# Numerators of a linear-attention kernel as 64x64 tiles, moved to the next batch's query phase

### What does this kernel compute?

```
x = x + layernorm(attn(layernorm(x)))          # x: (8, 512, 128)
x = x + layernorm(ffn(layernorm(x)))

attn(x):                                       # per head h, D = 64
    q = elu(x @ Wq) + 1;  k = elu(x @ Wk) + 1;  v = x @ Wv;  g = sigmoid(x @ Wg + bg)
    kv = einsum('bhnd,bhne->bhde', k, v);  k_sum = k.sum(tokens)
    z = 1 / clip(einsum('bhnd,bhd->bhn', q, k_sum), 1e-6)
    out = einsum('bhnd,bhde->bhne', q * D**-0.5, kv) * z[..., None] * g
    return merge_heads(out) @ Wo

ffn(x):
    dx = x - x_prev;  xr = x_prev + mu_r * dx;  xk = x_prev + mu_k * dx
    return sigmoid(xr @ W_r.T) * (square(relu(xk @ W_k.T)) @ W_v.T)
```

### What was edited?

A numerator group now covers four heads (two chunks): four 64x64 matmuls, one in each quarter of the array, write two banks, and `kv` holds only the 64x64 blocks. The heads of a chunk are paired anew (`head_of`), and the columns of Wq are permuted to match. The program of a batch has three phases: the K phase broadcasts z of b-1 and gates it in place, the Q phase makes the numerators and six eighths of the output projection of b-1, the gate phase the remaining two. The two groups of denominators become one, and so do the two of k-transpose-v. Q and K projections use two banks instead of four (K already did, except for the first batch), the gate projection three. The transposed x has two buffers, and its transposition for the next batch comes before the last gate projection. The tails of older batches move: the attention norm is applied in the next K phase, the feed-forward products run in the Q phase, the mix transposes and their statistics in the gate phase. `num_begun` is a semaphore that is only counted up. The core of the diff:

```diff
+def head_of(j, s):
+
+
+    return 4 * (j // 2) + j % 2 + 2 * s
+
...
+        def kbank(b, i):
+
+            return ybank[i % 4] if isinstance(b, int) and b == 0 else ybank[i % 2]
 
...
 
             def ktv(b, half):
...
-                    for head in range(2):
-                        h = 2 * pair + head
-                        at = KVW * (pair % PAIRS)
-                        mm = pe.matmul(abank[half][D * head:D * head + D, at:at + KVW],
+                for j in range(PAIRS * half, PAIRS * half + PAIRS):
+                    for s in range(2):
+                        h = head_of(j, s)
+                        at = KVW * (j % PAIRS)
+                        mm = pe.matmul(abank[half][D * s:D * s + D, at:at + KVW],
                                        ktx[:, D * h:D * h + D], wv_aug[:, h, :], start=True, stop=True,
-                                       tile_position=(0, D * head), skip_group_check=True)
+                                       tile_position=(0, D * s), skip_group_check=True)
                 mm.then_inc(ktv_ready, 1)
 
-            def project_q(b, c):
+            def project_q(b, par, c):
                 if c < 2:
                     need(pe, k_ready, b, NK, NK - 1 + c)
+                else:
+                    need(pe, q_ready, b, NC, c - 1)
+                cols = slice(P * c, P * c + P)
+                split_matmul(ybank[c % 2][:, :], w_hi["q"][:, cols], w_lo["q"][:, cols],
+                             xt_hi[par][:, :], xt_lo[par][:, :]).then_inc(yq_ready, 1)
+
+            def project_g(b, par, c):
+                if c < 2:
+                    need(pe, q_ready, b, NC, NC - 1 + c)
                 elif c == 2:
-                    need(pe, gz_ready, b, NC, 0)
-                elif c == 3:
                     need(pe, o_ready, b, NC, 0)
                 else:
-                    need(pe, q_ready, b, NC, c + 1 - YB)
+                    need(pe, th_ready, b, NC, (1, 2, 3, 5, 6)[c - 3])
                 cols = slice(P * c, P * c + P)
-                split_matmul(ybank[c % YB][:, :], w_hi["q"][:, cols], w_lo["q"][:, cols],
-                             xt_hi[:, :], xt_lo[:, :]).then_inc(yq_ready, 1)
-
-            def project_g(b, c):
-                if c < YB:
-                    need(pe, q_ready, b, NC, c + NC + 1 - YB)
-                else:
-                    need(pe, th_ready, b, NC, c + 1 - YB)
-                cols = slice(P * c, P * c + P)
-                split_matmul(ybank[c % YB][:, :], w_hi["g"][:, cols], w_lo["g"][:, cols],
-                             xt_hi[:, :], xt_lo[:, :]).then_inc(yg_ready, 1)
-
-            def denominators(b, half):
-
-                need(pe, ksum_ready, b, 2, half + 1)
-                need(pe, q_ready, b, NC, 4 * half + 4)
-                if half == 0:
-                    need(pe, at_ready, b, 1, 0)
-                for j in range(4):
-                    c = 4 * half + j
-                    mm = pe.matmul(dbank[DW * j:DW * j + DW, :], ksum_w[:, c, :], q[:, c, :],
-                                   start=half == 0, stop=half == 1, tile_position=(0, DW * j),
-                                   skip_group_check=True)
-                if half == 1:
...
-            def broadcast_z(b, c):
+                split_matmul(gbank[c][:, :], w_hi["g"][:, cols], w_lo["g"][:, cols],
+                             xt_hi[par][:, :], xt_lo[par][:, :]).then_inc(yg_ready, 1)
+
+            def denominators(b):
+
+                need(pe, ksum_ready, b, 2, 2)
+                need(pe, q_ready, b, NC, NC)
+                need(pe, o_ready, b, NC, -1)
+                for half in range(2):
+                    for j in range(4):
+                        c = 4 * half + j
+                        mm = pe.matmul(ybank[2][DW * j:DW * j + DW, :], ksum_w[:, c, :], q[:, c, :],
+                                       start=half == 0, stop=half == 1, tile_position=(0, DW * j),
+                                       skip_group_check=True)
+                mm.then_inc(den_ready, 1)
+
+            def transpose_den(b):
+                need(pe, den_out, b, 1, 1)
+                transposes(ybank[2], lambda t: den[:, P * t:P * t + P]).then_inc(den_tr, 1)
+
+            def transpose_z(b):
+                need(pe, zt_ready, b, 2, 2)
+                transposes(ybank[2], lambda t: zt[:, t, :, :]).then_inc(z_tr, 1)
+
+            def broadcast_z(b, c, banks):
                 if c == 0:
                     need(pe, z_ready, b, 1, 1)
-                    need(pe, kv_ready, b, 4, 2)
-                elif c == 1:
-                    need(pe, th_ready, b, NC, NC - 1)
-                else:
-
-                    need(pe, gz_ready, b, NC, c - 1 if spare(b, 2) else c)
...
-
-            def numerator(b, c):
-                if c == 0:
-                    need(pe, kv_ready, b, 4, 4)
                 elif c == 1:
                     need(pe, th_ready, b, NC, NC)
                 else:
-                    need(pe, o_ready, b, NC, c - 1 if spare(b, 2) else c)
-                pe.matmul(numbank(b, c)[:, :], kv[:, c, :], q[:, c, :], start=True, stop=True).then_inc(num_ready, 1)
+                    need(pe, gz_ready, b, NC, c - 1)
+                pe.matmul(banks[c % 2][:, :], sel[:, c, :], z[:, :], start=True, stop=True).then_inc(zb_ready, 1)
+
+            def numerators(b, p, banks):
+                if not isinstance(b, int):
+                    pe.sem_inc(num_begun, 1)
+                for row in range(2):
+                    for col in range(2):
+                        j = 2 * p + col
+                        rows = slice(D * row, D * row + D)
+                        mm = pe.matmul(banks[row][D * col:D * col + D, :], kv[rows, j, :], q[rows, j, :],
+                                       start=True, stop=True, tile_position=(D * row, D * col),
+                                       skip_group_check=True)
+                mm.then_inc(num_ready, 1)
...
-            def outputs_and_k(b, main, one, two):
-
+                transposes(sbank, lambda t: mix_t[:, P * t:P * t + P]).then_inc(mix_tr, 1)
+
+            def k_phase(b, par, one, two):
                 for i in range(NK):
-                    if one and i == 0:
-
-                        for c in range(2):
-                            broadcast_z(b - 1, c)
-                            numerator(b - 1, c)
-                    if one and i > 1:
-                        broadcast_z(b - 1, i)
-                        numerator(b - 1, i)
-                    if main:
-                        project_k(b, i)
-                    if main and i >= A_LAG:
+                    if one:
+                        broadcast_z(b - 1, i, ybank[2:4])
+                    project_k(b, par, i)
+                    if i >= A_LAG:
                         add_ktx(b, i - A_LAG)
-                    if one and i >= WO_LAG:
-                        project_out(b - 1, i - WO_LAG)
-
-                    if two and i == 1:
-                        tail_x2(b - 2, b if main else b - 1)
-                    if two and i == 4:
-                        tail_r(b - 2)
-                    if two and i == 5:
-                        tail_k(b - 2)
                     if two and i == 6:
-                        tail_v(b - 2)
-                    if not main and i == NK - 1:
-                        project_out(b - 1, NC - WO_LAG)
-                    if two and i == NK - 1:
-                        tail_mix(b - 2)
-
-            def q_and_gate(b, one, ahead):
-
+                        tail_x2(b - 2)
+
+            def q_phase(b, par, one, two):
                 first = isinstance(b, int) and b == 0
                 if first:
-                    pe.wait_ge(w_hi_ready, 1)
+                    pe.wait_ge(w_hi_ready, 2)
                     pe.wait_ge(w_lo_ready, 1)
+                for p in range(QUADS):
+                    if one:
+                        if p == 0:
+                            need(pe, gz_ready, b - 1, NC, NC)
+                            need(pe, kv_ready, b - 1, 2, 2)
+                        else:
+                            need(pe, o_ready, b - 1, NC, 2 * p)
+                        numerators(b - 1, p, ybank[2:4])
+                    for c in (2 * p, 2 * p + 1):
+                        project_q(b, par, c)
+                        if c < A_LAG:
+                            add_ktx(b, NK - A_LAG + c)
+                        if c == 4:
+                            if first:
+                                pe.wait_ge(wv_ready, 2)
+                            ktv(b, 0)
+                            ktv(b, 1)
+                    if one and p > 0:
+                        project_out(b - 1, 2 * p - 2)
+                        project_out(b - 1, 2 * p - 1)
+                    if two and p == 0:
+                        tail_r(b - 2)
+                    if two and p == 1:
+                        tail_k(b - 2)
+                    if two and p == 2:
+                        tail_v(b - 2)
+
```

(257 more changed lines are left out.)

316 lines of the change are left out of this document (152 added, 164 removed).

### What does the profiler show before the change?

The page is one execution under the profiler, slowest core; times in us unless marked ns, Lnnn a source line. Parts: engine busy times, 40 slices in busy tenths (PEclk is TensorE's granted clock), DMA queues, the critical chain, the costliest instruction groups (busy, mean ns, idle before and its releaser), DMA issues.

```text
span 413.2 us, 6852 instructions
## 1 busy us (share of the span) xinstructions
PE 377.8 (91%) x1785; PEld 255.8 (62%) x1785; DVE 320.2 (77%) x811; ACT 270.7 (66%) x488; POOL 240.3 (58%) x196
## 2 busy tenths in 40 slices
PE   1569999999999999999999999999999999999633
PEld 0346667766676666766676666757676667655322
DVE  3689486877788886977788886987798875787684
ACT  2575776578747876678747876678657975674412
POOL 1384089327972498437962598338952698237431
PEclk9999999999999999999999999999999999999956
DMA  8960100010001000020001000010000000010000
GB/s 217 241 140 5 49 0 2 1 49 5 0 2 52 25 0 0 0 76 0 0 0 51 25 0 0 23 53 0 0 0 25 25 1 0 28 27 0 1 26 26
DMA packets 16024, 12.15 MB, mean 29 GB/s; under 512 B 1035, under 2 KB 14859, under 8 KB 16004
## 3 DMA queue, kind: packets, MB, share of 16 engines
q1 hardware_dynamic: 15714, 11.18, 10.4%
q10 hardware_dynamic: 292, 0.77, 0.7%
HBM read 9.85 MB, written 2.10 MB: 29 GB/s over the span
## 4 chain that ended last, share of the span: by engine, by line
PE 85%; DVE 7%; issue 2%; DMA 2%; POOL 1%; ACT 1%; SPq 0%; POOLq 0%; ACTq 0%; DVEq 0%
PE bank L278 19%; PE bank L280 17%; PE bank L279 17%; PE bank L394 13%; PE bank L370 4%; PE bank L385 3%; PE bank L284 3%; PE bank L335 2%; DMA gate_out<-in_L_attn_Wk_dram 2%; PE bank L437 1%; PE bank L441 1%; PE bank L432 1%; PE bank L548 1%; DVE tail L938 1%; PE bank L415 1%
## 5 line engine op out<-in xcount | busy, mean ns | idle before, releaser
L1136 POOL TENSOR_TENSOR k_lo<-kq,k_hi 128x512 fp32r<-128x512 f32 x64 | 92.3, 1443 | 9.9 <-ACT k_hi L595 9.9
L1142 POOL TENSOR_TENSOR o_lo<-gate_out,o_hi 128x512 fp32r<-128x512 f32 x64 | 82.3, 1287 | 20.8 <-ACT o_hi L629 20.8
L1125 POOL TENSOR_TENSOR rstd<-mv,power 128x4 f32<-128x4 f32 x29 | 29.3, 1011 | 64.6 <-DVE mv L803 64.6
L603 ACT ACTIVATE e<-bank,minus 128x512 f32<-128x512 f32 x64 | 43.3, 691 | 33.8 <-PE bank L280 32.9
L394 PE MATMUL bank<-kq,kv 128*128 128x512 f32 x128 | 65.3, 591 | 0.0
L877 DVE SCALAR_TENSOR_TENSOR gz<-gate_out,bank 128x512 f32<-128x512 f32 x64 | 43.7, 683 | 24.2 <-PE bank L385 23.7
L831 DVE SCALAR_TENSOR_TENSOR kq<-e,bank 128x512 f32<-128x512 f32 x64 | 43.8, 684 | 21.6 <-ACT e L589 21.1
L589 ACT ACTIVATE e<-bank,minus 128x512 f32<-128x512 f32 x64 | 42.9, 679 | 22.5 <-PE bank L280 22.4
L837 DVE SCALAR_TENSOR_TENSOR kq<-e,bank 128x512 f32<-128x512 f32 x64 | 43.7, 685 | 11.2 <-ACT e L603 10.6
L595 ACT ACTIVATE k_hi<-kq 128x512 fp32r<-128x512 f32 x64 | 40.4, 631 | 17.2 <-DVE kq L831 16.4
L629 ACT ACTIVATE o_hi<-gate_out 128x512 fp32r<-128x512 f32 x64 | 39.9, 623 | 17.5 <-DVE gate_out L883 17.4
(11 more groups left out here) (135 smaller groups left out, 844.1 us busy)
## 6 DMA issues: line engine op xcount, KB each, us to landing
x_in<-in_L_attn_x_dram SPq DMA_DIRECT2D x8, 256.0 KB, 2.9
x_res<-in_L_attn_x_dram SPq DMA_DIRECT2D x8, 256.0 KB, 2.7
out_dram<-y_out SPq DMA_DIRECT2D x7, 256.0 KB, 2.4
cst<-in_consts_dram ACTq DMA_DIRECT2D x1, 656.0 KB, 9.7
gz<-in_L_attn_Wo_dram SPq DMA_DIRECT2D x1, 512.0 KB, 17.2
tail<-in_L_attn_Wk_dram SPq DMA_DIRECT2D x1, 448.0 KB, 4.6
gate_out<-in_L_attn_Wk_dram SPq DMA_DIRECT2D x1, 448.0 KB, 6.4
tail<-in_L_attn_Wq_dram SPq DMA_DIRECT2D x1, 448.0 KB, 9.4
```

The costliest lines, as they stand in the source:

```text
L603: act.activation(e[:, c % RING, :], ybank[c % YB][:, :], ACT.Exp, bias=minus1[:, 0:1]).then_inc(eq_ready, 1)
L1136: pool.tensor_tensor(k_lo[:, i % RING, :], k[:, i, :], k_hi[:, i % RING, :].bitcast(F32), ALU.subtract).then_inc(klo_ready, 1)
L1142: pool.tensor_tensor(o_lo[:, c % RING, :], o[:, c, :], o_hi[:, c % RING, :].bitcast(F32), ALU.subtract).then_inc(olo_ready, 1)
```

### What were the times without the change?

| what | before |
| --- | --- |
| time, median of three runs | 415.47 us (415.17 to 415.47) |
| profiled execution, first to last instruction | 413.2 us |
| TensorE busy | 377.8 us (91%) |
| VectorE busy | 320.2 us (77%) |
| ScalarE busy | 270.7 us (66%) |
| GpSimd busy | 240.3 us (58%) |
| TensorE's share of the chain that ended last | 85% |

### What was predicted before the run?

TensorE was taken to bound the kernel. Per batch, 2.6 us less work and 7 us of waits turned 46 into 50.4 us; over six and a half batches 6 to 29 us slower, likeliest 18.5, so 434 us, range 410 to 452.

### Faster or slower?

Change in run time: +30.2%.

The changed kernel takes 541.25 us (median of four runs, 539.22 to 541.91) against 415.4 us (also four runs), a ratio of 1.3025 with a 95% interval of 1.2999 to 1.3051. The forecast was 434 us: the side was right, the size far off, and 541 us lies well above the range.

The account below looks back on a forecast made before the run.

Parts of the forecast that it names:

- The forecast's sum: Whole batch: 46 - 2.6 + 7 = 50.4 us, 4.4 more than before; with half of the waits hidden, 0.9 more.
- What the tiles save: Numerators on TensorE: 6.9 us a batch before, four groups of 64x64 tiles at 4 x 1.2 = 4.8 us after.
- The wait at the batch's end: End of gate phase: ScalarE's four normalisations, last tanh and split of x delay the next K projection, 3 us.
- The charge of 2.5 us for the K phase: K phase: VectorE's 16 passes and older attention norm, with two banks limiting TensorE's lead, make it wait 2.5 us.
- The denominator chain behind the mix statistics: Denominator chain, now placed after the mix statistics: about 1.5 us more a batch.
- the list of waits: Waits the new phase order brings each batch: K phase 2.5 us, batch's end 3 us, denominators 1.5 us.
- six and a half batches: Whole run: the added time a batch counted over six and a half batches, 6 to 29 us slower, likeliest 18.5.

### Why the prediction fell short

The main cause of the 126 us is the place that the change gave to the feed-forward chain of the batch two back. The seven steps from its attention norm to the transposed input of the feed-forward block stand in one K phase, and the receptance, key and value products one pair of chunks apart behind them, with next to no slack at the hand-overs between engines. Each engine runs its program in order, so a late step stops the current batch's work behind it too. With only that chain moved one slot later, all work kept, the kernel took 473.66 us instead of 541.25, 67.6 of the 126 us. The one batch before any such chain exists points the same way without an edit, though it lacks all work of an older batch and not only the chain's place: it takes 44.0 us against 42.7, each later batch 64.5 against 46.0.

Over the six full batches the move took a batch from 64.5 to 53.0 us. Where those 11.4 us lay can be read from the two traces. TensorE's idle time in a batch was 64.5 - 50.24 = 14.3 us with the chain in its tight place and 7.4 us with it moved. The other 4.6 us are busy time, 50.24 against 45.68 us for the same work, and nearly all of it fits the clock: after TensorE had waited 4.3 us for the normalised input, the granted clock was at the lower of its two levels (1.2 instead of 2.4 GHz) for 4.0 us, and projection matmuls started 0.43 instead of 0.23 us apart; after it had waited 2.6 us for the shifted input of the receptance product, the clock was low again (0.60 over 3.8 us), and a group of four tiles took 1.92 instead of 1.02 us. The mean granted clock of that batch was 0.92, and 1.00 in one with the chain moved; over all six it was 0.91 and 0.98.

The forecast's sum was 46 - 2.6 us of work + 7 us of waits = 50.4 us a batch, the waits being 2.5 us in the K phase, 3 us at the batch's end and 1.5 us for the denominators. Point by point:

- What the tiles save, 2.1 of those 2.6 us a batch, was priced right in the rows and somewhat high in time. A group of four took 1.02 us at the full clock and 0.2 us more in the next matmul, as the forecast took over from the four denominator strips. The Trainium skill says of this, under "TensorEngine Tiling (Array Packing)", Key Properties, that changing the tiling mode drains TensorE; the trace agrees, with 0.43 instead of 0.23 us for the first matmul behind each group. Undoing the tiles alone, with the kv copies that belong to them, cost 22 us in the changed kernel and 11.4 us where most waits had been removed, there 1.2 us in each of the six full batches.
- The wait at the batch's end, forecast at 3 us, was 2.6 us. Taking ScalarE's four normalisations out of its way was worth only 4.6 us in all, less than 1 us a batch.
- The charge of 2.5 us for the K phase, where VectorE has 16 passes and a layer norm, fits what is left once the chain is moved: in 14.5 us TensorE is busy for 12.23 and VectorE for 13.61. That this load is what holds TensorE there was read from the trace and not tried apart.
- The denominator chain behind the mix statistics, forecast at 1.5 us, cost 0.8 us.
- The step that failed is the list of waits ("what comes is waiting"): it priced the waits of the current batch's chunks and counted the older batch only as work (its norm as 3 us of VectorE, its products as TensorE time). It did not follow that batch's own chain from engine to engine through the new order. That missing term was at least the 11.4 us a batch that the move gave back, 68 us over six batches, larger than the rest of the list. The sum also took every matmul at the full clock; the lower level is most of 4.6 of those 11.4 us.
- The forecast counted six and a half batches and nothing more for the two ends of the run, which grew by 6.1 us before the first denominators and by 8.2 us behind the last.

With the chain moved a batch is 53.0 us, 7.0 more than before where the forecast's sum had 4.4 more. In one such batch of 53.1 us TensorE was idle for 7.4 us, near the 7 us of waits forecast (1.6 of them still for the older batch's chain), and busy for 45.68 where the sum had 43.4; where these 2.3 us lie was not followed.

Of the remaining 58 us, the two further moves (split of x first, denominators first) gave back 14.4 us, which left the kernel at 459.28 us. What is left there is 5.3 us a batch over six batches, with waits of 0.2 to 1.8 us spread over the split of x, the shift for the receptance, the gates, the low halves of k and the elu of k. The 6 us before the first denominators and the time behind the last (8.2 us more than before in the changed kernel, 7.2 with the chain moved, 3.8 with all three moves) were located in the windows and not run apart; their cause stays open.

### What carries over to other kernels?

When phases of a software pipeline are laid out anew, write down for every older stage the chain of hand-overs with its engines, and check that each step has time between its producer's place and its own in every in-order program; a stage's work can be small and its place still cost three to six times what was saved elsewhere (67.6 us against 11 to 22 us from the tiles here). A first batch that lacks the older stage is a free experiment: compare its period with a full batch's, in the kernel before and in the changed one (42.7 and 46.0 us, 44.0 and 64.5 us here), before any edit is tried. Time won on the bounding engine is worth having only if the new order keeps that engine fed.

### What did the runs show of the hardware?

Four 64x64 tiles of fp32, two in each half of the rows and writing two banks, ran side by side: 1.02 us for all four over 512 columns, against 0.86 us for one 128x128 matmul of the same width. A wait of TensorE of some microseconds can cost more than its own length: after 4.3 us idle the next matmuls ran at the 1.2 GHz level, 0.43 us apart, and with that wait removed by the moved chain one batch ran at a granted clock of 1.00 throughout (0.98 over six). Not every wait did so: behind the 2.6 us wait at the end of the same batch's gate phase the matmuls stayed 0.23 us apart, at 1.00. The Trainium skill, "TensorE: Matmul & The Clock Gate", Part 1, names the levels of 1.2 and 2.4 GHz; the trace agrees, with 0.43 and 0.23 us from one 512-column matmul to the next.
